# Scan stage: the skip term x*D is added by TensorE, and ScalarE copies the outputs out of PSUM

**Trace summary.** One profiled execution on the slowest core, in us unless ns is written; L12 is line 12 of the kernel. 1 busy time (PEld: TensorE's weight loads), 2 busy tenths in 40 slices (PEclk: granted clock), 3 DMA queues, 4 the chain that ended last, 5 costly groups with the idle time before them and its releaser, 6 DMA issues.

```text
span 2713.4 us, 36545 instructions
## 1 busy us (share of the span) xinstructions
PE 2336.9 (86%) x12184; PEld 1781.3 (66%) x12184; DVE 1968.0 (73%) x3075; ACT 1555.5 (57%) x3395; POOL 946.4 (35%) x862
## 2 busy tenths in 40 slices
PE   5998999768877868886997999998799998988678
PEld 4345357656665756665775788876688877866566
DVE  4745743579997679998535778874778785299995
ACT  1652741389984379985102766662566665389841
POOL 3022136200014300004675466664566764521110
PEclk8997999989999979998998999999899999999888
DMA  6243238031211131311232011121111211210000
GB/s 218 61 119 96 64 111 278 20 125 55 94 58 40 36 118 55 101 55 28 78 109 58 28 49 57 47 55 55 39 47 44 62 44 55 71 39 17 13 1 32
DMA packets 104113, 185.35 MB, mean 68 GB/s; under 512 B 10648, under 2 KB 19480, under 8 KB 103800
## 3 DMA queue, kind: packets, MB, share of 16 engines
q1 hardware_dynamic: 103928, 183.01, 22.8%
HBM read 151.58 MB, written 31.00 MB: 67 GB/s over the span
## 4 chain that ended last, share of the span: by engine, by line
PE 55%; DVE 22%; ACT 10%; issue 9%; DMA 1%; POOL 1%; SPq 0%; DVEq 0%; ACTq 0%; POOLq 0%
PE ps L733 47%; PE ps L747 5%; DVE m L1817 3%; PE ps L894 2%; ACT tables L1391 2%; DVE m L1844 2%; ACT m L1413 2%; DVE k_low L2033 1%; DVE f_lo L1606 1%; DMA stack_scratch<-a 1%; DVE tables L2033 1%; DVE k_rows L2040 1%; ACT a L1308 1%; DVE f_hi L1605 1%; PE ps L1011 1%
## 5 line engine op out<-in xcount | busy, mean ns | idle before, releaser
L671 POOL TENSOR_SCALAR w_hi<-w_in 128x512 fp32r<-128x512 f32 x346 | 254.2, 735 | 1244.0 <-DMA w_in<-units 694.7
L672 POOL TENSOR_TENSOR w_lo<-w_in,w_hi 128x512 fp32r<-128x512 f32 x346 | 473.0, 1367 | 28.9
L733 PE MATMUL ps<-hT_hi,w_lo 128*128 128x512 f32 x864 | 366.5, 424 | 31.6 <-ACT loose L1267 12.9
L733 PE MATMUL ps<-hT_hi,w_hi 128*128 128x512 f32 x864 | 348.8, 404 | 0.0
L733 PE MATMUL ps<-hT_lo,w_hi 128*128 128x512 f32 x864 | 347.8, 403 | 0.0
L1844 DVE TENSOR_TENSOR_SCAN m<-m,m 128x1028 f32<-128x1028 f32 x128 | 304.2, 2377 | 10.4 <-ACT m L1413 3.8
L1391 ACT ACTIVATE tables<-ps,m 128x256 f32<-128x256 f32 x512 | 201.2, 476 | 54.1 <-PE ps L747 53.3
L747 PE MATMUL ps<-tables,m 128*128 128x128 f32 x1024 | 145.7, 286 | 96.3 <-DVE m L1844 86.7
L1413 ACT ACTIVATE m<-m_rows,negA 128x256 f32<-128x256 f32 x512 | 218.9, 517 | 0.2
L733 PEld LDWEIGHTS ps<-hT_hi,w_lo 128*128 128x128 f32 x864 | 169.7, 196 | 71.5 <-issue 23.0
L733 PE MATMUL ps<-g,g 128*128 128x128 f32 (+3 forms) x704 | 173.2, 394 | 37.3 <-ACT g L1469 14.7
(11 more groups left out here) (265 smaller groups left out, 5314.9 us busy)
## 6 DMA issues: line engine op xcount, KB each, us to landing
w_in<-units SPq DMA_DIRECT2D x357, 256.0 KB, 2.6
w_hi<-halves_scratch SPq DMA_DIRECT2D x62, 256.0 KB, 3.5
w_lo<-halves_scratch SPq DMA_DIRECT2D x62, 256.0 KB, 4.3
stack_scratch<-a SPq DMA_DIRECT2D x48, 256.0 KB
a<-stack_scratch SPq DMA_DIRECT2D x64, 192.0 KB, 4.4
m<-bc_scratch SPq DMA_DIRECT2D x16, 512.0 KB, 5.5
halves_scratch<-w_hi SPq DMA_DIRECT2D x31, 256.0 KB, 3.3
halves_scratch<-w_lo SPq DMA_DIRECT2D x31, 256.0 KB, 3.5
```

Of the source, the lines that this page charges most:

```text
L671: c["did"](nc.gpsimd.tensor_scalar(w_hi[:, r], w, 1.0, 1.0, ALU.mult, ALU.mult), s["unit_hi"])
L672: c["did"](nc.gpsimd.tensor_tensor(w_lo[:, r], w, w_hi[:, r].bitcast(F32), ALU.subtract), s["unit_split"])
L733: ins = T.matmul(out, lhsT, rhs, start=start, stop=stop)
```

**Old kernel.**

| | before |
|---|---|
| median of 3 runs | 2716.22 us (2705.57 to 2719.83) |
| profiled execution, its own time | 2715.15 us |
| its span | 2713.4 us |
| VectorE busy | 1968.0 us (73%) |
| ScalarE busy | 1555.5 us (57%) |
| TensorE matmul busy | 2336.9 us (86%) |
| scans (L1844), 128 of them | 304.2 us busy, mean 2377 ns |
| first and last scan start | 560.8 and 1259.7 us |

**Reference program.**

```python
def step(state, inp):
    dt_t, B_t, C_t, u_t = inp
    dA = jnp.exp(dt_t[..., None] * A)
    state = state * dA + (dt_t * u_t)[..., None] * B_t[:, None, :]
    y = jnp.einsum('bdn,bn->bd', state, C_t)
    return (state, y)
...
_, ys = jax.lax.scan(step, init, xs)
y = ys.transpose(1, 0, 2) + x * D
y = y * jax.nn.silu(gate)
return y @ W_out.T
```

**Patch.** TensorE adds x*D in the last group of each pair: for each of the two tiles, one 128x128 by 128x256 matmul of a diagonal matrix of D (m_D) with the tile of x, into bank 7 ahead of the turned states. ScalarE makes the eight diagonals in the first half of each sequence (the identity times a column of D), and it copies the finished bank 7 over x, two copies of 128x256 a pair, in the place of VectorE's two scalar_tensor_tensor. In ScalarE's program the copies stand in group g == 1 of the next pair, after the states of the pair's last group are kept and before the decays for the group after. For the last pair of a sequence they stand at the end of the scan.

```diff
@@ buffers
+        m_D = cut("m", DT * P, DT)
@@ TensorE
+                def skipped(r):
+
+                    i, at = 2 * j % DT + r, half * HL
+                    pe.wait_ge(s["m_D"], b * DT + i + 1)
+                    T.matmul(ps[:, 7, r * HL:(r + 1) * HL], m_D[:, i], m_xs[:, i, at:at + HL], start=False, stop=False)
+
                 def outputs(g, part):
...
                     need(s["m_hT_kept"])
                     st = 2 * g + part
+                    if g == PER_PAIR - 1:
+                        skipped(part)
@@ ScalarE
+                def outputs_kept(n):
+
+                    at = n - first
+                    act.wait_ge(s["m_y"], 2 * n + 2)
+                    for r in range(2):
+                        tokens = at // PER_HALF * HL
+                        go(A(m_xs[:, 2 * (at // PER_PAIR) % DT + r, tokens:tokens + HL], ps[:, 7, r * HL:(r + 1) * HL], ACT.Copy), s["m_y_kept"])
...
                 if local >= 2:
                     states_kept(n - 2)
+                if g == 1 and local > PER_PAIR:
+                    outputs_kept(n - 2)
+                if half == 0 and g in (2, 3):
+                    i = 2 * j + g - 2
+                    go(A(m_D[:, i], ident, ACT.Copy, scale=col("D", i, i + 1)), s["m_D"])
                 last_kept(n - 2)
                 decays(n + 1)
...
                 if local == groups - 1:
                     states_kept(n - 1)
                     states_kept(n)
+                    outputs_kept(n)
@@ VectorE
-                def skip():
-
-                    pair = held.pop()
-                    at_t = pair // (DT // 2) % 2 * HL
-                    need(s["m_y"], 2 * PER_PAIR)
-                    for r in range(2):
-                        i = 2 * pair % DT + r
-                        y = m_xs[:, i, at_t:at_t + HL]
-                        go(V.scalar_tensor_tensor(y, y, col("D", i, i + 1), ps[:, 7, r * HL:(r + 1) * HL], ALU.mult, ALU.add), s["m_y_kept"])
...
-                if held and g == 1:
-                    skip()
...
-                if g == PER_PAIR - 1:
-                    held.append((2 * b + half) * (DT // 2) + j)
-                    if (half, j) == (1, DT // 2 - 1):
-                        skip()
```

More of the change, by code:

```diff
@@ L243 @@
 m_proj m_pad_zero m_pad m_conv m_silu m_ssm m_ssm_kept m_rms_in m_rms_sqrt m_rows m_turned m_rows_kept m_bc_out m_bc_in_0 m_bc_in_1
-m_dt_pre m_dt_exp m_dt_ln m_dt_clip m_dt_sub m_dt m_last_kept m_st_zero m_dA m_u m_h m_hT m_hT_kept m_y m_y_kept
+m_dt_pre m_dt_exp m_dt_ln m_dt_clip m_dt_sub m_dt m_last_kept m_st_zero m_dA m_u m_h m_hT m_hT_kept m_D m_y m_y_kept
 g_v g_v_kept g_k g_q g_swap g_cos g_rot g_roped g_q_high g_k_split g_q_split g_scores g_shift g_exp g_inv g_p g_turned g_pT_act g_pT_dve
@@ L1600, in _ @@
             done = {"g": 0, "rows": 0, "low": 0, "swap": 0}
-            own, held = c["own"], []
+            own = c["own"]
             def split(hi, lo, src, sem):
```

**Forecast.** VectorE was taken to bound the scans, with ScalarE becoming the limit in first halves. Second halves giving back 5 to 7 us, first halves costing 0 to 6 and ends moving left about 3 us gain: 2713 us, range 2699 to 2729.

**Effect.** Slower: a run takes 0.62% more time than it did.

| | before | changed |
|---|---|---|
| median | 2718.02 us (6 runs, 2705.57 to 2722.86) | 2735.0 us (6 runs, 2728.78 to 2737.09) |
| ratio to before, 95% interval | | 1.0062 (1.0035 to 1.0088) |
| measured a second time | 2713.82 us (23 runs) | 2729.27 us (12 runs), ratio 1.0051 (1.0028 to 1.0075) |
| profiled execution, its own time and its span | 2715.15 us, 2713.4 us | 2735.01 us, 2732.6 us |
| first scan starts at | 560.8 us | 569.7 us |

The account below looks back on a forecast made before the run.

Parts of the forecast that it names:

- VectorE sets the pace, and 0.87 us per pair come off it: Scan stage: VectorE is the limit; two 478 ns instructions per pair leave it, 13.9 to 15.3 us over 16 pairs.
- ScalarE's added work: 0.8 us of copies, 0.5 us of diagonals, a wait of 1.6 to 2.2 us per pair: ScalarE in the scan: copies and wait in every pair, diagonals in first halves; 3 to 3.5 us more per first-half pair.
- In second halves ScalarE has 4 us of idle per pair, so 5 to 7 us are gained there: Second halves of the scans: with ScalarE 12% idle, VectorE's 0.9 us per pair is gained in most of 8 pairs.
- First halves cost 0 to 6 us: First halves of the scans: ScalarE, with about 2.4 us idle, becomes the limit; each of 8 pairs 0 to 1 us longer.
- The decays run a group ahead and hide single delays: ScalarE's decays in the scan: about a group ahead, so single delays stay hidden; no size given.
- The strongest way to the other side, 2732 us: ScalarE's wait also delays the decays in second halves, 1 us per pair over all 16; no separate chance given.
- The ends of the scan move by about 1 us each: The two ends of the scan: each moves by about 1 us.
- The sum of about 3 us: Whole kernel: second halves give back 5 to 7 us, first halves cost 0 to 6, ends move; gain about 3 us.

**Why the prediction was wrong.**

**The main cause of the measured time** (2735.0 us against 2718.02) that was found is the place of ScalarE's copies. A pair is two channel tiles and lasts eight groups. In group 1 of the next pair TensorE has not finished the outputs, and ScalarE stood for 1.5 to 2.0 us per pair (2.9 and 1.4 at the ends of the two sequences), 30.2 us in all. In two pairs of each sequence the activation of the feed-forward gate and the first of the time steps stand in line right behind, and TensorE's next feed-forward piece and VectorE's use of it wait for them. Those four pairs of 16 got 2.4 to 4.1 us longer, 12.2 us together, and the other twelve gained 5.3. In a second profile the four lost 9.3 us. How much a pair lost went with TensorE's clock: 1.6 to 1.7 us where it stayed at 2.4 GHz, and up to 4.1 us where it spent 6.8 us at 1.2 GHz. With the same copies one group later the four pairs fell back, the scans got 12.8 us shorter, and the kernel took 2710.86 us, a ratio of 0.9983 (0.9957 to 1.0009) to the kernel before, where the changed one had 1.0062 (1.0035 to 1.0088) and, in a second measurement, 1.0051 (1.0028 to 1.0075).

The prediction's steps:

- *VectorE sets the pace, and 0.87 us per pair come off it.* Right. In the pairs where nothing stood in the way the kernel gained 0.7 to 1.0 us each. Only 14 of the 16 pairs' skips stand between a sequence's first and last scan, so 11.05 us came off there and not 13.9 to 15.3.
- *ScalarE's added work: 0.8 us of copies, 0.5 us of diagonals, a wait of 1.6 to 2.2 us per pair.* Right in size: 0.66 us for the two copies, and waits of 1.5 to 2.0 us. The diagonals took 0.41 us each and not 0.25, and the products 0.59 us for each tile, 0.43 us until the next matmul started, so 0.9 us per pair and not 1.1.
- *In second halves ScalarE has 4 us of idle per pair, so 5 to 7 us are gained there.* This is the step that failed. The 12% of idle are a mean over 120 us; the wait comes at one point, and what stands behind that point matters. The eight pairs of the second halves together lost 2.4 us (1.8 in a second profile) where 5 to 7 were to be gained: two of them lost 2.5 and 3.2 us, against gains of 0.8 to 1.0 in four others. The schedule shows it beforehand: copies fall on groups 9, 17, 25, 33, 41, 49 and 57 of a sequence and the gate's activations on 10, 16, 22, 28, 34 and so on, so groups 9 and 33 have one right behind them. Group 57 has one behind it as well and did not lose; in the last pair of a sequence ScalarE prepares no time steps for a next one, which is a likely reason and wasn't tested. That such a delay would also meet TensorE at its lower clock was no term of the prediction.
- *First halves cost 0 to 6 us.* They cost 4.5 (2.8 in a second profile), in the range, but not as put: not every pair 0 to 1 us, but two pairs 4.1 and 2.4, and the others between 0.8 less and 0.4 more. That the total fell into the range was luck.
- *The decays run a group ahead and hide single delays.* True of the decays: VectorE's waits for them stayed at 3.8 us. But two other things that ScalarE makes have less room: the gate's activation, behind which TensorE's feed-forward piece waits, and the kept last states. VectorE's waits for these grew from 2.0 to 17.9 us. The strongest way to the other side, 2732 us, named the late decays and second halves; its time was near the measured one, its mechanism was not what happened.
- *The ends of the scan move by about 1 us each.* The sum of about 3 us is 6 less 3 and does not hold these 2 us; with them the forecast gain was about 1 us. From the last scan of a sequence to VectorE's multiplication with the gate it took 9.7 and 11.3 us before, and 12.0 and 10.4 after, so one end moved by 2.3 us and the other came 0.9 earlier. The longer one is read from this timeline of the changed kernel:

```profile
860.54 0.95 PE L1008 MATMUL ps<-m,m 128*128 128x256 f32 x2 [0.49 <-ACT tables L1400]
861.29 1.06 PE L1020 MATMUL ps<-tables 128*128 128x128 f32 x4
...
864.09 0.66 ACT L1409 ACTIVATE m<-ps 128x256 f32<-128x256 f32 x2 [2.88 <-PE ps L1020]
...
864.76 1.28 ACT L1466 ACT_TABLE_LOAD   x1
...
866.99 0.60 ACT L1466 ACTIVATE loose<-ps 128x512 f32<-128x512 f32 x1 [0.94 <-PE ps L734]
867.62 0.69 DVE L1869 TENSOR_TENSOR loose<-m,loose 128x512 f32<-128x512 f32 x1 [6.41 <-ACT loose L1466]
```

TensorE ran here at the lower of its two levels, 1.2 GHz (granted clock 0.51 from 860.8 to 864.2 us; 1.00 in the same place before), where a product moves the next matmul by 0.85 us and not by 0.43. The outputs ended 2.1 us later than before, and ScalarE and VectorE followed.

The Trainium skill has a rule that bears on the main cause. Its page "PSUM — Partial Sum Buffer", section "Engine vs sequencer instructions", says that the queues of ScalarE, VectorE and GpSimd are strictly first in, first out, and that matmuls start and finish in program order. The traces agree for ScalarE: the gate's activation, whose own input was ready, came 9.0 us after the first scan of its pair and not 6.4, behind a wait and copies that have nothing to do with it.

**What stays open.** The scans lost 6.9 us and their two ends 1.4 us, which makes 8.3 of the measured 17.0 (the two profiles are 19.2 us apart); in the second profile it was 4.6 and 3.4, so 8.0 of 15.5. The rest lies where the change has no instruction, most of it ahead of the first scan, which started at 560.8 us in the profile of before and at 569.7 and 567.9 in those of the changed kernel. That stretch varies by itself: in the profiles of the other seven kernels that were run it started at 566.2 to 573.9 us in five and at 556.5 and 557.0 in two, and it was long where TensorE's clock was low for long: 70.5 us of it at the lower level in the case with 556.5 us, 121.9 in the one with 573.9. Over 66 runs of the kernel before, the time goes from 2697.26 us at a mean granted clock of 0.948 to 2740.79 at 0.927. The kernel with VectorE's copies, whose scans were 0.9 us shorter than before, was measured at a ratio of 1.0035, too, so such a difference can come from outside the scans. Whether the change itself has a part in it, the runs don't tell. Nor do they tell the gate's activation from the time steps' behind it, or what set off the lower clock in the four pairs.

**What to carry to other kernels.**

When an operation moves to another engine, its length is the smaller question; look up where in that engine's program it stands, what it waits for there, and what stands in line behind the wait. Mean idle time does not show this: line up the periods (here copies every 8 groups, the gate's activations every 6) and look at the pairs where they meet. Work that finishes off an earlier stage can stand one stage later than it could first run, where its input is long ready; here that alone took 12.8 us out of the scans between two profiles. And before a pair's loss is put down to waits alone, read the granted clock inside the pair: the mean over 100 us was the same before and after, and yet one pair lost 4.1 us with the lower clock and 1.7 without.

**What the hardware showed beside it.**

Each load of ScalarE's table in the changed kernel's trace took 1.28 us. Of the 32 in its two scans 30 have no more than 0.02 us on either side, and two stand behind a wait for VectorE. A load at 628.53 us, for one, stands 0.02 us behind the end of the instruction before it, and the next activation starts 0.02 us after its end:

```profile
626.80 1.71 ACT L1430 ACTIVATE m<-m_rows,negA 128x256 f32<-128x256 f32 x4
628.53 1.28 ACT L1381 ACT_TABLE_LOAD   x1
629.83 0.64 ACT L1381 ACTIVATE m_rows<-m_rows 128x512 f32<-128x512 f32 x1
```

The Trainium skill's page "ScalarE: Activation LUTs", section "What ACT_TABLE_LOAD costs", gives about 1283 ns for the load, which the trace bears out, and a drain of about 1380 ns with it for every switch, which it doesn't: by that rule each switch would take 2.66 us, and these 30 take 1.3. The measurement decides.
